# Mixture of experts after attention: the second projection gives its results by features instead of by tokens

## The edit

`down` now loads the W2 blocks as weights and streams the gated values, 512 tokens at a time, so that its results stand by features: 128 features on the partitions, 512 tokens along the row. The weight of a token is then needed along the row, the same in all partitions. `turn_weights` transposes the 8-column weight table of a batch on TensorE, ScalarE copies it out, one transfer writes it to memory as 8 rows of 1024, and one transfer per expert reads a row back into all 128 partitions, into a ring of four buffers. The eighth expert's sum is transposed back by `turn_result`, and `result` works from PSUM; the part of the result that doesn't depend on the experts (h times gb plus residual) is computed by GpSimd (`base_of_result`) before.

```diff
@@ -275,7 +275,11 @@
         PX0 = {2: AT[:, 0, NG:2 * NG, :], 3: AT[:, 0, 0:NG, :]}
         PX = [P[:, 0, :, :], P[:, 1, :, :], AT[:, 1, 0:NG, :], AT[:, 1, NG:2 * NG, :]]
         RES = [late[:, 2 + b, :].rearrange("p (t d) -> p t d", d=D) for b in range(B)]
-        TA, ACC = [TS[:, i, :].rearrange("p (t d) -> p t d", d=D) for i in range(2)]
+        TA, ACC = TS[:, 0, :], TS[:, 1, :]
+        WT = [OE[0:E, :], RD[0:E, :]]
+        WB = AT[:, 1, :, :].rearrange("p (n a) q -> p n (a q)", n=4)
+        rows_of = nc.dram_tensor("weight_rows", (B, E, S), F32).ap()
         AOT = HQ[1][:, :]
         junk = [FT[:, :], XN[:, 0, :, :].rearrange("p t d -> p (t d)")]
         junk2 = TS[:, 0, :].rearrange("p (n q) -> p n q", q=CH)
...
@@ -367,11 +371,38 @@
                         row = 32 * g + MROW
                         sp.dma_start(QT[J % 2][row:row + 1, c * CH:(c + 1) * CH].bitcast(F32),
                                      MR2[c][HALF * g:HALF * g + HALF, :].bitcast(F32)).then_inc(s["qdma"], 16)
-            for b in range(B):
+            def weight_rows(b):
                 for c in range(NC):
-                    sp.wait_ge(s["y"], b * NC + c + 1)
-                    sp.dma_start(out[b, c * CH:(c + 1) * CH].rearrange("(t p) d -> p t d", p=128),
-                                 RES[b][:, c * HALF:(c + 1) * HALF, :]).then_inc(s["out"], 16)
+                    sp.wait_ge(s["wtc"], 2 * b + c + 1)
+                    sp.dma_start(rows_of[b][:, c * CH:(c + 1) * CH], WT[c]).then_inc(s["wto"], 16)
+            def spread_row(x):
+                b = x // E
+                sp.wait_ge(s["wto"], 32 * (b + 1))
+                if x >= 4:
+                    sp.wait_ge(s["acc1"], 2 * (x - 4) + 2)
+                sp.dma_start(WB[:, x % 4, :], rows_of[b, x % E].partition_broadcast(128)).then_inc(s[f"wb{x % 4}"], 16)
+            def result_out(b, c):
+                sp.wait_ge(s["y"], b * NC + c + 1)
+                sp.dma_start(out[b, c * CH:(c + 1) * CH].rearrange("(t p) d -> p t d", p=128),
+                             RES[b][:, c * HALF:(c + 1) * HALF, :]).then_inc(s["out"], 16)
+            sp.wait_ge(s["pv2"], HEADS * PV2)
+            weight_rows(0)
+            for x in range(E):
+                spread_row(x)
+            weight_rows(1)
+            for x in range(E, E + 4):
+                spread_row(x)
+            for c in range(NC):
+                result_out(0, c)
+            for x in range(E + 4, B * E):
+                spread_row(x)
+            for c in range(NC):
+                result_out(1, c)
             sp.wait_ge(s["out"], 16 * B * NC)
         @block.gpsimd
...
@@ -501,8 +532,19 @@
                             spread_rms(6, NT)
                         if (J, pvi) == (7, 2):
                             newton(11, NT, False)
+            def base_of_result(b, c):
+                own = half_of(c)
+                pool.wait_ge(s["h2b"], 2 * b + c + 1)
+                link(pool.tensor_tensor(RES[b][:, own, :], H2[b][:, own, :], bc(modr[:, b, 2, :], HALF), ALU.mult))
+                pool.tensor_tensor(RES[b][:, own, :], RES[b][:, own, :], X[:, b, own, :], ALU.add).then_inc(s["hx"], 1)
+            for c in range(NC):
+                base_of_result(0, c)
             spread_rms(8, NT)
             newton(12, NT, False)
+            for c in range(NC):
+                base_of_result(1, c)
         @block.scalar
         def _(act):
...
@@ -773,6 +815,15 @@
             router_exp(0)
             sums2_out(HEADS - 1, 1)
+            def weights_turned(b):
+                for c in range(NC):
+                    act.wait_ge(s["wt"], 2 * b + c + 1)
+                    if b == 0:
+                        act.wait_ge(s["ovt"], HEADS * NC)
+                    else:
+                        act.wait_ge(s["wto"], 32)
+                    act.activation(WT[c], (PV, XP)[c][0:E, :], ACT.Copy).then_inc(s["wtc"], 1)
             for b in range(B):
                 for e in range(E):
                     for t in range(4):
@@ -782,6 +833,8 @@
                             act.wait_ge(s["g"], n - 1)
                         act.activation(SG[:, t % 2, :], SC[:, t % 2, 0, :], ACT.Silu).then_inc(s["silu"], 1)
                         if b == 0:
+                            if (e, t) in ((0, 1), (6, 1)):
+                                weights_turned(e // 6)
                             for kind, i, c in LATER.get((e, t), []):
                                 beside(kind, i, c)
                             if (e, t) in ((1, 0), (2, 0)):
...
@@ -1197,25 +1250,28 @@
             def accumulate(x, c):
                 b, e = x // E, x % E
-                own = half_of(c)
+                own = slice(c * CH, (c + 1) * CH)
                 n = x * 2 + c
                 dve.wait_ge(s["down"], n + 1)
-                if e == 0:
-                    dve.wait_ge(s["wf"], b + 1)
+                dve.wait_ge(s[f"wb{x % 4}"], 16 * (x // 4 + 1))
                 if n >= 2:
                     dve.wait_ge(s["acc2"], n - 1)
-                tt(TA[:, own, :], tiles(MX[:, c, :]), WF[:, b, own, e:e + 1].to_broadcast([128, HALF, D]),
-                   ALU.mult).then_inc(s["acc1"], 1)
+                tt(TA[:, own], MX[:, c, :], WB[:, x % 4, own], ALU.mult).then_inc(s["acc1"], 1)
                 dve.wait_ge(s["acc1"], n + 1)
                 if b and e == 0:
-                    dve.wait_ge(s["y"], c + 1)
-                tt(ACC[:, own, :], ACC[:, own, :] if e else H2[b][:, own, :], TA[:, own, :], ALU.add).then_inc(s["acc2"], 1)
+                    dve.wait_ge(s["rT"], c + 1)
+                if e:
+                    tt(ACC[:, own], ACC[:, own], TA[:, own], ALU.add).then_inc(s["acc2"], 1)
+                else:
+                    dve.tensor_copy(ACC[:, own], TA[:, own]).then_inc(s["acc2"], 1)
             def result(b, c):
                 own = half_of(c)
-                dve.wait_ge(s["acc2"], ((b + 1) * E - 1) * 2 + c + 1)
-                link(tt(RES[b][:, own, :], ACC[:, own, :], bc(modr[:, b, 2, :], HALF), ALU.mult))
-                tt(RES[b][:, own, :], RES[b][:, own, :], X[:, b, own, :], ALU.add).then_inc(s["y"], 1)
+                o = (PV, XP)[c][:, :]
+                dve.wait_ge(s["rT"], 2 * b + c + 1)
+                dve.wait_ge(s["hx"], 2 * b + c + 1)
+                link(tt(tiles(o), tiles(o), bc(modr[:, b, 2, :], HALF), ALU.mult))
+                tt(RES[b][:, own, :], tiles(o), RES[b][:, own, :], ALU.add).then_inc(s["y"], 1)
             def later(x, t):
...
@@ -1238,16 +1294,15 @@
                 for t in (1, 2, 3):
                     gated(x, t)
                     later(x, t)
-                    if x == E and t < 3:
-                        result(0, t - 1)
+                    if x == E and t > 1:
+                        result(0, t - 2)
                 accumulate(x, 0)
                 if x < B * E - 1:
                     gated(x + 1, 0)
                     later(x + 1, 0)
-                else:
-                    result(1, 0)
                 accumulate(x, 1)
-            result(1, 1)
+            for c in range(NC):
+                result(1, c)
         @block.tensor
         def _(pe):
...
@@ -1714,10 +1771,8 @@
                 pe.wait_ge(s["g"], x * 4 + 2 * c + 2)
                 if x:
                     pe.wait_ge(s["acc1"], (x - 1) * 2 + c + 1)
-                for t in range(4):
-                    for f in range(2):
-                        ins = mm(MX[:, c, t * 128:(t + 1) * 128], G[:, c, f, t * 128:(t + 1) * 128],
-                                 W2T[:, e, f * D:(f + 1) * D], start=(f == 0), stop=(f == 1))
+                for f in range(2):
+                    ins = mm(MX[:, c, :], W2T[:, e, f * D:(f + 1) * D], G[:, c, f, :], start=(f == 0), stop=(f == 1))
                 ins.then_inc(s["down"], 1)
             def later(x, t):
@@ -1727,17 +1782,52 @@
                     beside(*event)
                     in_xp = event
+            def turn_weights(b):
+                nonlocal in_xp
+                pe.wait_ge(s["wf"], b + 1)
+                if b == 0:
+                    pe.wait_ge(s["ov"], HEADS * NC)
+                else:
+                    pe.wait_ge(s["wtc"], 1)
+                taken(*in_xp)
+                for c, o in enumerate((PV, XP)):
+                    for t in range(HALF):
+                        ins = pe.transpose(o[0:E, t * 128:(t + 1) * 128], WF[:, b, c * HALF + t, :], ident)
+                    ins.then_inc(s["wt"], 1)
+                in_xp = ("weights", b, 1)
+            def turn_result(b, c):
+                pe.wait_ge(s["acc2"], ((b + 1) * E - 1) * 2 + c + 1)
+                if b == 0:
+                    pe.wait_ge(s["wtc"], 2 + c + 1)
+                else:
+                    pe.wait_ge(s["y"], c + 1)
+                o = (PV, XP)[c]
+                for t in range(HALF):
+                    i = c * HALF + t
+                    ins = pe.transpose(o[:, t * 128:(t + 1) * 128], ACC[:, i * 128:(i + 1) * 128], ident)
```

(13 more changed lines are left out.)

## The computation

```
h = rmsnorm(x, ln2_w)                       # T tokens x 128
rprobs = softmax(h @ gate_w.T)              # T x 8
topw, topi = top_k(rprobs, 2); topw /= sum(topw)
wfull = zeros(T, 8); wfull[t, topi[t]] = topw[t]
out = 0
for e in range(8):
    g = silu(h @ w1[e].T) * (h @ w3[e].T)   # T x 256
    out += (g @ w2[e].T) * wfull[:, e:e+1]  # T x 128
x = residual + gb * (x + out)               # gb: one row of 128 per batch
```

## Baseline

| | before |
|---|---|
| median of 3 runs | 1190.49 us (1190.46 to 1191.82) |
| the profiled execution: its own time | 1191.12 us |
| the profiled execution: span of the trace | 1189.4 us |
| TensorE busy | 1143.7 us (96%) |
| VectorE busy | 777.8 us (65%) |
| ScalarE busy | 598.2 us (50%) |
| GpSimd busy | 623.5 us (52%) |
| chain that ended last | TensorE 84%, VectorE 8%, issue 4%, ScalarE 3%, GpSimd 1% |
| `down` (line 1719), TensorE | 64.8 us busy, 512 records of 280 ns |
| granted TensorE clock, mean | 0.989 |

### Profiler output for the unedited kernel

How to read it: one execution, slowest core, us unless ns; L and a number is a source line. 1 busy time by engine, 2 the same in 40 slices (tenths; PEclk the granted TensorE clock), 3 DMA queues, 4 the chain that set the end, 5 groups by cost and what they waited for, 6 DMA issues and landing times.

```text
span 1189.4 us, 18245 instructions
## 1 busy us (share of the span) xinstructions
PE 1143.7 (96%) x6744; PEld 647.6 (54%) x6744; DVE 777.8 (65%) x1376; ACT 598.2 (50%) x874; POOL 623.5 (52%) x458
## 2 busy tenths in 40 slices
PE   5899999999999999999999998999999998999997
PEld 3444454445544445445444454565555564788886
DVE  6766666557666566766567756687877774566655
ACT  2255564444555445654445554475666668443221
POOL 1288888678897778988768965233211112100000
PEclk9699999999999999999999999999999999999999
DMA  6000000000000000000000000000000000000000
GB/s 202 1 1 2 1 2 1 1 1 1 2 1 1 1 1 2 1 1 2 1 1 2 1 1 2 1 2 2 1 2 1 2 2 1 1 1 1 19 1 18
DMA packets 9847, 8.48 MB, mean 7 GB/s; under 512 B 3360, under 2 KB 9248, under 8 KB 9504
## 3 DMA queue, kind: packets, MB, share of 16 engines
q1 hardware_dynamic: 9760, 7.32, 2.0%
HBM read 6.01 MB, written 1.05 MB: 6 GB/s over the span
## 4 chain that ended last, share of the span: by engine, by line
PE 84%; DVE 8%; issue 4%; ACT 3%; POOL 1%; DMA 0%; SPq 0%; DVEq 0%; ACTq 0%
PE SC L1408 19%; PE PV L1419 19%; PE MX L1382 6%; PE PV L1645 6%; PE MX L1719 5%; PE SC L1664 5%; PE MX L1499 4%; PE XP L1365 3%; PE XP L1426 3%; PE XP L1288 2%; DVE MC L921 2%; DVE M L999 2%; PE SC L1707 2%; PE SC L1709 2%; PE SC L1708 2%
## 5 line engine op out<-in xcount | busy, mean ns | idle before, releaser
L465 POOL TENSOR_TENSOR TS<-TS,P 128x1024 f32<-128x1024 f32 x192 | 456.5, 2378 | 90.4 <-ACT P L579 70.0
L921 DVE TENSOR_REDUCE MC<-MX 128x2 f32<-128x1024 f32 x246 | 301.1, 1224 | 160.2 <-PE MX L1382 156.6
L579 ACT ACTIVATE P<-SC 128x1024 f32<-128x1024 f32 x256 | 248.8, 1023 | 212.5 <-PE SC L1408 207.9
L1419 PE MATMUL PV<-P,V 128*64 128x512 f32 x1024 | 247.9, 602 | 0.0
L1408 PE MATMUL SC<-QHL,KK 64*128 64x512 f32 x1024 | 165.1, 400 | 0.0
L1419 PEld LDWEIGHTS PV<-P,V 128*64 128x64 f32 x1024 | 64.2, 136 | 115.6 <-issue 88.5
L747 ACT ACTIVATE P<-SC 128x1024 f32<-128x1024 f32 (+1 forms) x96 | 89.1, 952 | 62.4 <-PE SC L1664 61.9
L1382 PE MATMUL MX<-KK,QHL 64*128 64x512 f32 x492 | 113.0, 455 | 7.2 <-DVE MC L921 6.2
L476 POOL TENSOR_SCALAR_AFFINE_SELECT P<-P 128x256 f32<-128x256 f32 x64 | 26.0, 407 | 175.7 <-ACT P L747 175.6
L1408 PEld LDWEIGHTS SC<-QHL,KK 64*128 64x128 f32 x1024 | 94.2, 186 | 39.5 <-issue 23.9
L462 POOL TENSOR_TENSOR TS<-P 128x1024 f32<-128x1024 f32 x32 | 75.8, 2367 | 71.7 <-ACT P L579 71.7
(11 more groups left out here) (303 smaller groups left out, 1694.4 us busy)
## 6 DMA issues: line engine op xcount, KB each, us to landing
W13T<-in_L_ffn_w SPq DMA_DIRECT2D x1, 2048.0 KB, 8.1
X<-in_L_attn_x SPq DMA_DIRECT2D x2, 512.0 KB, 5.6
W2T<-in_L_ffn_w SPq DMA_DIRECT2D x1, 1024.0 KB, 9.9
MWB<-MR SPq DMA_DIRECT2D x64, 2.0 KB
out<-AT SPq DMA_DIRECT2D x4, 256.0 KB, 2.3
wqs<-in_L_attn_Wq SPq DMA_DIRECT2D x1, 512.0 KB, 4.1
wos<-in_L_attn_Wo SPq DMA_DIRECT2D x1, 512.0 KB, 5.5
QTA<-MWB SPq DMA_DIRECT2D x32, 2.0 KB
```

Of the source, the lines that this page charges most:

```text
L465: pool.tensor_tensor(TS[:, U % 2, :], TS[:, U % 2, :], buf1(kt), ALU.add).then_inc(s["sum"], 1)
L579: act.activation(buf1(kt), SCW[:, kt % 2, :], ACT.Exp, scale=DK ** -0.5).then_inc(s["exp"], 1)
L921: dve.tensor_reduce(MC[:, i % 2, :, i // 2], place(T, i), AX_X, ALU.max).then_inc(s["mred"], 1)
L1419: ins = mm(PV[64 * h:64 * h + 64, :], V1[b][:, kt, :], buf1(kt)[:, h * CH:(h + 1) * CH], start=(kt == 0), stop=(kt == NT - 1))
```

## Timing with the edit

About level: a run takes 0.42% more time than it did.

| | before | after |
|---|---|---|
| median | 1191.03 us (6 runs) | 1195.49 us (6 runs, 1194.95 to 1197.06) |
| ratio to before, 95% interval | | 1.0042 [1.0032, 1.0052] |
| the profiled execution: its own time | 1191.12 us | 1194.95 us |
| the profiled execution: span | 1189.4 us | 1192.9 us |

The account below looks back on a forecast made before the run. The prediction took TensorE to bound the experts. Its terms, -1 + 2 + 1.5 + 0.8 + 0.8 + 0.8, summed to +4.9 us, so 1195.3 us, with a range of 1190.5 to 1199.5.

Parts of the forecast that it names:

- in the steady part nothing else shortens. What is added lies mostly on TensorE's path: Steady part of the experts: VectorE's two operations per half keep their width; added work falls mostly on TensorE.
- one `down` shrinks from 1.78 to about 1.75 us: Queued down at the experts: four passes over 512 columns replace sixteen over 128; 32 downs give back about 1 us.
- The route to a faster kernel: All 32 downs fall from 2.05 to 1.75 us, first row in time: gains 9.6, costs 4.4, 1185.3 us; faster 0.08.
- The first expert: At the first expert: turning eight tiles, about 0.9 us, then waiting for ScalarE's two copies, 0.6 each; about 2 us.
- VectorE would then wait 1.5 us for the first row: First accumulation: it comes before the row is back from memory, so VectorE stalls, partly hidden from TensorE; about 1.5 us.
- the 5.6 us of the 512 KB load: Rows going to memory and back to all partitions: an earlier 512 KB load took 5.6 us to land.
- The second batch's weights: Second batch: its weights add 0.8 us.
- The first batch's turned result: First batch: turning its result back adds 0.8 us.
- The end: Kernel end: a result of two VectorE operations no longer runs under the last down, and a turn is added; 0.8 us.

## Looking back

### Why the forecast of a small loss was right, and its sum was not

The forecast was 1195.3 us, 4.9 more than before by its terms (1190.49 and 4.9 make 1195.4); the median is 1195.49, 4.46 above the kernel before in the same runs. The number came out by luck: errors of the sum cancel. Without the term that it left out, not even the direction would have been measurable: the changed kernel without that work took 1191.89 us, a ratio to before of 1.0005 [0.9995, 1.0016].

The main cause of the outcome: GpSimd's new work on the second batch's result (h times gb plus residual) costs 3.0 to 3.6 us, the largest single term. With those four operations left out the changed kernel took 1191.89 us, and with them put off until the second expert of the second batch was accumulated 1192.02, instead of 1195.49. These are 1.3 and 1.4 us above the kernel before in their own runs, where the whole change was 4.46 above it. The step of the forecast that failed is "in the steady part nothing else shortens. What is added lies mostly on TensorE's path": it priced TensorE, ScalarE, the transfers and the end, and gave GpSimd no term. Its operations run at the third expert, while VectorE splits the weights of a later one; those two VectorE operations went from 0.42 and 0.69 us to 1.48 and 1.65, TensorE idled 2.01 us for the gated product behind them, and its granted clock then fell to 0.50 for about 3.4 us. In the trace the two losses make 3.63 us. The four operations added alone to the kernel before gave 2.1 us, the same idle time and no fall of the clock in its trace, so about 2 us are the hold-up and, in the traced execution of the changed kernel, 1.6 the clock. Why the clock fell in one and not in the other stays open.

Of this collision the Trainium skill states, on its page "SBUF — State Buffer" under "Who interferes with whom", that a VectorE instruction with two inputs in SBUF contends with a GpSimd instruction that reads SBUF, that a cast can contend too, in a mode that takes both of VectorE's port pairs, and that the pair which the two engines share is an exclusive lock. The traces agree: the subtraction of two SBUF operands and the cast were held up by about 1 us each, and the products with a PSUM operand stayed at 0.69. Which mode the cast ran in, no row shows.

The forecast held that one `down` shrinks from 1.78 to about 1.75 us and 32 of them give about 1 us. The mechanism is right, the size was off: the distance from down to down fell by about 0.08 us, and the exchanged form alone, in the kernel before, gave 2.2 us (1188.36 against 1190.59). The route to a faster kernel, 0.3 us per `down`, isn't there: the 2.05 us that the chain gives a `down` after a short wait became 1.98, not 1.75. The 0.26 to 0.27 us that such a start adds to a queued `down` is there in either form (2.05 and 1.78 before, 1.98 and 1.72 after).

The first expert was to lose about 2 us to the turn of the weights and ScalarE's copies; the trace has 1.85. That VectorE would then wait 1.5 us for the first row didn't happen. The forecast gave no time at which that transfer starts; it was issued at 1026.88, and the accumulation ran at 1032.51 with no wait. Even the 5.6 us of the 512 KB load that the forecast took would have fitted between the two, and the rows landed in 3.6 us (median of 16). The second batch's weights were to cost 0.8 and cost 0.62 in their half. The first batch's turned result was to cost 0.8 and cost 0.24: the two downs behind the turns start without the short wait that they had before, so part of the turns fills it. The end was to cost 0.8 and cost 0.60.

Term by term, the forecast had -1 + 2 + 1.5 + 0.8 + 0.8 + 0.8 and nothing for GpSimd, 4.9 in all. The two traces have -2.03 + 1.85 + 0 + 0.62 + 0.24 + 0.60 and 3.63 for GpSimd, 4.91 from the first `up` to the last VectorE operation. Apart from the form's gain and GpSimd's work these terms are read from one trace each, and no run separates them; together they are borne out by the distance from the kernel with the exchanged form alone to the changed kernel without GpSimd's work, 3.5 us (1188.36 to 1191.89) against 3.3 by the traces.

### What to carry to other kernels

When a change moves elementwise work to an idle engine, ask what the other engines do at that moment: GpSimd had 52% of the span busy and much idle time at the end, and 5.6 us of its work cost 3.0 to 3.6 us at one place and nothing measurable at another, in the same kernel. A wait that puts off such work to a stretch where its neighbour works from PSUM or idles was enough here. An operation that nobody waits for can still be the one that costs, when a waited-for one stands behind it on its engine. Exchanging what is loaded and what streams gave little (2.2 us in 32 downs); the layout that it forces on the next steps cost more (3.5 us), so that even with GpSimd's work out of the way the changed kernel isn't measurably faster or slower than before (ratio 1.0008 [0.9999, 1.0018]).

### What the runs showed of the hardware

GpSimd's products and sums of 128x512 float32 values in SBUF didn't run side by side with VectorE's cast from SBUF, nor with a VectorE operation that has two inputs in SBUF. GpSimd first: the 0.42 us cast took 1.48, the 0.69 us subtraction 1.65. VectorE first: GpSimd's 1.29 us product took 1.81. The lost time stands inside the duration of the later operation, not in front of it as a wait. VectorE operations with one operand in PSUM weren't touched (0.69 us). Nor were a reduction and a reciprocal with one input in SBUF (0.22 and 0.20 us, as before), while the product with two inputs behind them took 0.73 us instead of 0.23 (changed kernel, ahead of the experts):

```profile
1018.16 1.28 POOL L539 TENSOR_TENSOR AT<-H2a,modr 128x512 f32<-128x512 f32 x1
1018.31 0.22 DVE L1210 TENSOR_REDUCE st<-WF 128x8 f32<-128x64 f32 x1
...
1018.56 0.20 DVE L1211 RECIPROCAL st<-st 128x8 f32<-128x8 f32 x1
...
1018.80 0.73 DVE L856 TENSOR_TENSOR WF<-WF,st 128x64 f32<-128x64 f32 x1
```

One idle time of 2.01 us in the middle of dense work was followed by half the clock in one traced execution (0.50 for about 3.4 us) and by the full clock in another, of another kernel.

Sixteen transfers of 512 KB, each one row of 4 KB read for all 128 partitions, landed in 3.6 us (median). While the first of them ran (DMA share 1.00), VectorE's cast and subtraction kept 0.42 and 0.69 us.
